# Scores and maxima of three 16-head attention layers issued as pairs of 64-row array tiles, key tiles in pairs, mask and maximum in one matmul

**Profiler page.** One profiled execution on the slowest core, in us unless ns is written; L12 is line 12 of the kernel. 1 busy time (PEld: TensorE's weight loads), 2 busy tenths in 40 slices (PEclk: granted clock), 3 DMA queues, 4 the chain that ended last, 5 costly groups with the idle time before them and its releaser, 6 DMA issues. The chain is left out here.

```text
span 2936.6 us, 53226 instructions
## 1 busy us (share of the span) xinstructions
PE 2668.3 (91%) x22817; PEld 1702.5 (58%) x22817; DVE 1313.6 (45%) x3437; ACT 879.9 (30%) x1462; POOL 229.6 (8%) x239
## 2 busy tenths in 40 slices
PE   3999989999899998999989999899998999999998
PEld 2556655566555665566655665556655566555665
DVE  4444453444534454244543436444363443634435
ACT  1233232332223322333223333233332332323323
POOL 3000020000200001000110001100020000200002
PEclk9999998999989998999989999999998999989999
DMA  2100000000100001000010000100001000010000
GB/s 88 35 22 2 30 4 34 22 2 30 37 1 22 2 30 37 1 22 1 30 37 1 22 1 30 37 22 1 30 1 37 22 2 30 1 37 22 2 30 2
DMA packets 19274, 59.93 MB, mean 20 GB/s; under 512 B 1538, under 2 KB 16127, under 8 KB 16640
## 3 DMA queue, kind: packets, MB, share of 16 engines
q1 hardware_dynamic: 19000, 56.08, 5.6%
HBM read 55.49 MB, written 0.46 MB: 19 GB/s over the span
## 5 line engine op out<-in xcount | busy, mean ns | idle before, releaser
L592 ACT ACTIVATE probs<-score,key_bias 128x448 f32<-128x448 f32 (+2 forms) x592 | 375.8, 635 | 560.7 <-PE score L1025 560.7
L1044 PE MATMUL accum<-probs,v 128*17 128x56 f32 (+2 forms) x12544 | 374.8, 228 | 5.9 <-ACT probs L592 4.8
L592 ACT ACTIVATE probs<-score 128x448 f32<-128x448 f32 (+1 forms) x384 | 208.9, 544 | 509.2 <-PE score L1020 509.2
L648 DVE TENSOR_REDUCE row_max<-proj 112x1 f32<-112x500 f32 x288 | 184.7, 674 | 355.5 <-PE proj L980 355.5
L1044 PEld LDWEIGHTS accum<-probs,v 128*17 128x17 f32 (+2 forms) x12544 | 182.1, 94 | 211.1 <-issue 199.3
L722 DVE COPY probs<-accum 128x224 f32<-128x224 f32 (+1 forms) x32 | 14.4, 450 | 586.1 <-PE accum L1044 586.1
L1025 PE MATMUL score<-q_hi,ones 4*128 4x448 f32 (+2 forms) x592 | 273.7, 462 | 0.0
L888 PE MATMUL score<-q_x,k_hi 128*128 128x448 f32 (+2 forms) x592 | 250.8, 424 | 0.0
L889 PE MATMUL score<-q_x,k_lo 128*128 128x448 f32 (+2 forms) x592 | 217.0, 367 | 0.0
L890 PE MATMUL score<-q_x,k_hi 128*128 128x448 f32 (+2 forms) x592 | 216.8, 366 | 0.0
L1025 PEld LDWEIGHTS score<-q_hi,ones 4*128 4x128 f32 (+2 forms) x592 | 104.8, 177 | 185.0 <-issue 185.0
(11 more groups left out here) (199 smaller groups left out, 4625.4 us busy)
## 6 DMA issues: line engine op xcount, KB each, us to landing
wmlp<-w_mlp_dram SPq DMA_DIRECT2D x16, 2048.0 KB, 8.9
raw<-ctx_dram SPq DMA_DIRECT2D x9, 1408.0 KB
rawmask<-mask_dram SPq DMA_DIRECT2D x9, 328.1 KB
wf<-w_f_dram SPq DMA_DIRECT2D x1, 2048.0 KB
wmlp<-w_kv_dram SPq DMA_DIRECT2D x1, 1664.0 KB
raw<-ctx_dram SPq DMA_DIRECT2D x9, 92.0 KB
rp<-rows_dram SPq DMA_DIRECT2D x1, 560.0 KB
q_hi<-mx_hi SPq DMA_DIRECT2D x33, 1.8 KB
```

What stands on the lines that cost most here:

```text
L592: nc.scalar.activation(probs[0:kt, j % NPR, :], score[0:kt, j % 4, 0:GW], ACT.Exp, bias=bias).then_inc(exp_done, 1)
L648: ins = nc.vector.tensor_reduce(row_max[:, p, h:h + 1], src, AX.X, ALU.max)
L1044: ins = mm(accum[32 * quad:32 * quad + hd + 1, c:c + w], vt[0:kn, t, h, :], probs[0:kn, j % NPR, i * w:(i + 1) * w], start=quad not in ope ...
```

**Old kernel.**

| What | Before |
| --- | --- |
| Median of three runs | 2948.24 us |
| Span of the profiled execution | 2936.6 us |
| PE busy | 2668.3 us, 91% |
| DVE busy | 1313.6 us, 45% |
| ACT busy | 879.9 us, 30% |
| POOL busy | 229.6 us, 8% |
| Exponential of the 16-head layers, ACT | x592, 375.8 us, mean 635 ns |
| Idle of ACT ahead of it | 560.7 us, released by PE |
| Read of VectorE's accumulator, one behind each masked maximum | x640, 89.7 us, mean 140 ns |

**Task.**

```python
# x: 8 x 56 x 256, ctx: 8 x 1500 x 256, all float32; per layer
q, k, v = split_heads(x @ Wq, ctx @ Wk, ctx @ Wv)
scores = einsum("bhld,bhsd->bhls", q, k) * scale + mask
attn = softmax(scores, axis=-1)
x = norm_or_gate(x, einsum("bhls,bhsd->bhld", attn, v) @ Wo)
```

**Modification.** In layers 1 to 3 the queries of four heads are spread over 64 rows instead of eight heads over 128, and every score or unit matmul becomes two of 64 rows, one on rows 0 to 63 and one on rows 64 to 127, that write to two PSUM banks. A score matmul has 224 columns instead of 448. The mask leaves the exponential's bias: a fourth matmul with a stationary tile of ones and masks (`om`, made on GpSimd once in a batch) adds mask and maximum together. In all layers key tiles are taken in pairs: one exponential covers two tiles, `probs` and `score` have two double-width slots instead of four, and values follow one pair later. Score units come in duos that fill two banks; those after the first group all use the two banks of `proj` as one slot, where before they took turns in them. In layer 0 one reduction covers both banks. The steps that made the bias are gone.

```diff
-    return ((0, 390), (390, 390), (780, 388), (1168, 388))
+    return ((0, 398), (398, 398), (796, 398), (1194, 398))
...
 def key_tiles(layer):
 
-    t = [(128 * i, 128) for i in range(NT - 1)] + [(128 * (NT - 1), LAST)]
-    return t + [(LK, LQ)] if layer == 2 else t
-
-
-BEFORE_MAX = (6, 3, 3, 3)
+    t = [(128 * i, 128) for i in range(NT)]
+    return t + [(LKP, LQ)] if layer == 2 else t
+
+
+def tile_pairs(layer):
+
+    t = list(enumerate(key_tiles(layer)))
+    return [t[i:i + 2] for i in range(0, len(t), 2)]
+
+
+SCORES_AHEAD = (3, 4, 5, 4)
...
-    return [("s", layer, p, h) for p in range(4 * group, 4 * group + 4) for h in range(len(units(layer)))]
+    return [("s", layer, w, h) for w in (2 * group, 2 * group + 1) for h in range(len(units(layer)))]
...
+def pairs_of(layer, duo):
+
+    if layer == 0:
+        return (2 * duo, 2 * duo + 1)
+    first = 4 * (duo // 2) + duo % 2
+    return (first, first + 2)
...
-        nt = len(key_tiles(layer))
-        span = nt - BEFORE_MAX[layer]
+        nt = len(tile_pairs(layer))
+        span = SCORES_AHEAD[layer]
         for t in range(nt):
             out.append(("t", layer, g, t))
             if t < span:
                 out += ahead[len(ahead) * t // span:len(ahead) * (t + 1) // span]
-            if ahead and t == span + (layer > 0):
+            if ahead and t == span:
...
-        diag_max = q0_hi[0:4, 0:8 * PAIR]
-        ones4 = sb("ones4", [4, 128], F32R)
-        one_row = rawmask[0:1, :]
-        one_bf = sb("one_bf", [33, 1], BF16)
+        turned = sb("turned", [PAIR, 2, 64])
+        less_max = q_x[:, 2 * GW:3 * GW].rearrange("p (g c) -> p g c", g=2)
...
 
                 n = unit_no[s]
-                return score[:, n % 4] if s[2] < 4 else proj[:, n % 2]
+                return score[:, 2 * (n % 2):2 * (n % 2) + 2] if s[2] < 2 else proj
 
             def slot_mates(s):
 
                 n = unit_no[s]
-                return [m for u, m in unit_no.items() if m < n and (u[2] < 4) == (s[2] < 4)
-                        and (n - m) % (4 if s[2] < 4 else 2) == 0]
+                return [m for u, m in unit_no.items() if m < n and (u[2] < 2) == (s[2] < 2)
+                        and (s[2] >= 2 or (n - m) % 2 == 0)]
 
             def max_before(s):
...
+                        if s[0] == "om":
+
+                            if looped:
+                                pool.wait_ge(exp_done, steps_before[4])
+                            nc.gpsimd.tensor_scalar(om[:, :], mask_b[:, :], om_sel[:, 0:1], om_sel[:, 1:2],
+                                                    ALU.mult, ALU.add).then_inc(om_ready, 1)
+                            pool.wait_ge(om_ready, 1)
+                            for n, r in enumerate((32, 96)):
+                                nc.gpsimd.tensor_copy(om[r:r + 1, :], mask_i[r:r + 1, :]).then_inc(om_ready, 1)
+                                pool.wait_ge(om_ready, n + 2)
...
-                            j = steps_before[l] + g * len(key_tiles(l)) + t
-                            kt = key_tiles(l)[t][1]
+                            j = steps_before[l] + g * len(tile_pairs(l)) + t
+                            pair = tile_pairs(l)[t]
+                            kt = pair[0][1][1]
                             act.wait_ge(step_ready, j + 1)
-                            if j >= NPR:
-                                act.wait_ge(pv_done, j - NPR + 1)
-                            bias = 0.0 if l == 0 else key_bias[0:kt, int(l == 2), t:t + 1]
-                            nc.scalar.activation(probs[0:kt, j % NPR, :], score[0:kt, j % 4, 0:GW], ACT.Exp,
-                                                 bias=bias).then_inc(exp_done, 1)
+                            if j >= 2:
+                                act.wait_ge(pv_done, j - 1)
+                            src = score[0:kt, 2 * (j % 2):2 * (j % 2) + 2, 0:GW]
+                            dst = probs[0:kt, j % 2, :].rearrange("p (b c) -> p b c", b=2)
+                            w = GW if len(pair) == 2 else GW // 2
+                            nc.scalar.activation(dst[:, :, 0:w], src[:, :, 0:w], ACT.Exp).then_inc(exp_done, 1)
...
-                        _, l, p, h = s
+                        _, l, w, h = s
                         n = unit_no[s]
-                        k, w = units(l)[h]
+                        k, kw = units(l)[h]
                         dve.wait_ge(unit_ready, n + 1)
-                        src = slot(s)[0:PAIR, 0:w]
+                        src = slot(s)[0:PAIR, :, 0:kw]
                         if l == 0:
-                            ins = nc.vector.tensor_reduce(row_max[:, p, h:h + 1], src, AX.X, ALU.max)
+                            ins = nc.vector.tensor_reduce(row_max[:, 2 * w:2 * w + 2, h:h + 1], src, AX.X, ALU.max)
                         else:
                             m = mask_i if l == 2 else mask_b
-                            ins = nc.vector.tensor_tensor_reduce(src, src, m[0:PAIR, k:k + w], 1.0, -3.0e38,
-                                                                 ALU.add, ALU.max, row_max[:, p, h:h + 1])
+                            for i, p in enumerate(pairs_of(l, w)):
+                                ins = nc.vector.tensor_tensor_reduce(src[:, i], src[:, i], m[0:PAIR, k:k + kw], 1.0,
+                                                                     -3.0e38, ALU.add, ALU.max,
+                                                                     row_max[:, p, h:h + 1])
...
-                            tt(diag_max[:, g * GW:(g + 1) * GW].rearrange("p (h c) -> p h c", h=4),
-                               chain[0:4, 0:PAIR].unsqueeze(1).broadcast_to([4, 4, PAIR]),
-                               vec("ident", None, 0, 4)[:, 0:4].unsqueeze(2).broadcast_to([4, 4, PAIR]),
+                            halves = row_max[:, 4 * g:4 * g + 4, 0:len(units(l))]
+                            nc.vector.tensor_reduce(turned[:, :, 1:3],
+                                                    halves.rearrange("p (r i) h -> p r i h", r=2), AX.X,
+                                                    ALU.max, negate=True).then_inc(max_ready, 1)
+                            dve.wait_ge(max_turned, max_no[s])
+                            tt(less_max[:, g, :].rearrange("p (i c) -> p i c", i=2),
+                               chain[:, 0:PAIR].unsqueeze(1).broadcast_to([128, 2, PAIR]),
+                               (sel2 if l == 2 else sel)[:, :].unsqueeze(2).broadcast_to([128, 2, PAIR]),
                                ALU.mult).then_inc(max_rows, 1)
...
-                        for g in range(2):
-                            ins = tt(q_x[:, g * GW:(g + 1) * GW].rearrange("p (h q) -> p h q", h=8),
-                                     qh[:, g * LQ:(g + 1) * LQ].bitcast(F32).unsqueeze(1).broadcast_to([128, 8, LQ]),
-                                     vec("hm").unsqueeze(2).broadcast_to([128, 8, LQ]), ALU.mult)
-                        return ins
+                        return tt(q_x[:, 0:GW].rearrange("p (g h q) -> p g h q", g=2, h=4),
+                                  qh[:, 0:w].bitcast(F32).rearrange("p (g q) -> p g q", g=2).unsqueeze(2)
+                                  .broadcast_to([128, 2, 4, LQ]),
+                                  hm4[:, :].unsqueeze(1).unsqueeze(3).broadcast_to([128, 2, 4, LQ]), ALU.mult)
...
-                        o = bank[0:PAIR, 0:w]
-                        if l == 0:
-                            q = q0_hi[0:120, p * PAIR:(p + 1) * PAIR]
-                            mm(o, q, k0_hi[0:120, c:c + w], start=True, stop=False)
-                            ins = mm(o, q, k0_lo[0:120, c:c + w], start=False, stop=True)
-                        else:
-                            ins = mm(o, q_x[:, p * PAIR:(p + 1) * PAIR], k_hi[:, p // 4, c:c + w],
-                                     start=True, stop=True)
+                        for i, p in enumerate(pairs_of(l, duo)):
+                            o = bank[0:PAIR, i, 0:w]
+                            if l == 0:
+                                q = q0_hi[0:120, p * PAIR:(p + 1) * PAIR]
+                                mm(o, q, k0_hi[0:120, c:c + w], start=True, stop=False)
+                                ins = mm(o, q, k0_lo[0:120, c:c + w], start=False, stop=True)
+                            else:
+                                g, r = duo // 2, 64 * i
+                                x = g * 4 * LQ + (duo % 2) * PAIR
+                                ins = mm(o, q_x[r:r + 64, x:x + PAIR], k_hi[r:r + 64, g, c:c + w],
+                                         start=True, stop=True)
...
-                        if j - steps_before[l] >= 4:
-                            pe.wait_ge(exp_done, j - 3)
-                        o = score[0:kn, j % 4, 0:GW]
-                        if l == 0:
-                            q = q0_hi[0:122, g * GW:(g + 1) * GW]
-                            mm(o, k0_hi[0:122, k:k + kn], q, start=True, stop=False)
```

(162 more changed lines are left out.)

44 lines of the change are left out of this document (22 added, 22 removed).

**Predicted.** TensorE was taken to set the pace in 16-head attention before, VectorE to limit the first group after. The terms 2948 - 310 + 70 - 15 + 25 were given as about 2740 us, range 2650 to 2930.

**Outcome.** Slower: a run takes 6.0% more time than it did.

The kernel after takes 3135.03 us, the median of four runs (3112.80 to 3167.49), against 2948.47 us for the kernel before. The ratio is 1.0604, 95% interval 1.0536 to 1.0672: it is slower by 6%, where a gain of 7% was forecast. That layer 0 stays at half clock in all eight batches is shown for this execution alone.

What follows compares the result with a forecast made beforehand.

Steps and rivals of the forecast that it cites:

- the two array halves run side by side: 16-head layers: a pair of 224-wide matmuls takes about 0.11 us, a tile pair 1.6 to 1.7 us against 2.84.
- The counter-case: 16-head layers: loads of the halves go one after the other at 0.11 us each, so a score pair costs 0.22 us.
- VectorE would limit the first group of a 16-head layer, and the gain be about 310 us: Some 2.1 us per duo limits the first group; a layer takes 26 us against 38, over 24 layers about 310 us.
- layer 0 would wait in 72 steps: Layer 0: the single slot exposes a doubled reduction, about 1.2 us plus handover against 0.67, in 72 steps, costing 100 us.
- The 30 us that pairing was to give back: Layer 0: fewer mode changes give back 30 of the 100 us lost.
- the narrower query spread would save 15 us: The narrower spread of the queries saves 15 us.
- a lower clock would cost perhaps 25 us: Gaps with a lower granted clock cost perhaps 25 us.
- The strongest way to the other side: Serial half loads: 16-head layers gain only some 25 us, layer 0 loses 70, about 2990 us; chance of slower 0.19.
- The sum itself: Whole kernel: 2948 - 310 + 70 - 15 + 25, given as about 2740 us.

**Why the prediction was wrong.**

The main cause of the slowdown: in layer 0, of two maximum units in a row (each fills both banks of one slot, a "duo") the second waits 1.29 us for VectorE to read the slot, 72 times in a launch, and with these waits TensorE's granted clock, which is at 0.50 (1.2 GHz) when a batch enters the layer, does not return to 1.00 (2.4 GHz) anywhere in it. The forecast had put what the clock costs at some 25 us. In the profiled execution layer 0's attention takes 1088 us, all of it at half clock, instead of 619 us with 56 at half clock. With the changed kernel's paired order kept and the maxima in single banks by turns, so that the waits all but vanish, layer 0 takes 579 us and the kernel 2629 us instead of 3135.

Point by point:

- **That the two array halves run side by side** was right. A pair of 64-row, 224-column matmuls starts every 0.11 us, and a step of two key tiles takes 1.60 us where 1.6 to 1.7 was estimated. The counter-case, loads one after the other, would have shown 0.22 us. The Trainium skill ("TensorE: Matmul & The Clock Gate", section "Part 3: Packing small matmuls — row/col tiling") says that loads overlap running matmuls when they go to another row group; the trace agrees, with those 0.11 us.
- **That VectorE would limit the first group of a 16-head layer, and the gain be about 310 us** was right in kind and a little high. From the first to the last values matmul these layers fell from 871 to 604 us, 267 us in the profiled executions; with layer 0 alone put back the kernel took 2662.5 us, 281 less than before. A layer went from 36.3 to 25.2 us on average, 11.1 less, where the forecast took 38 and 26, and 24 times 12 is 288, not 310.
- **That layer 0 would wait in 72 steps** was right: the trace has 72 waits of up to 1.3 us, 93 us in all, against the 100 forecast. The 30 us that pairing was to give back there fit the version with pairs and without waits, 579 us against 619, though part of these 40 us is clock (10 instead of 56 us at 0.50).
- **That the narrower query spread would save 15 us** does not show: with layer 0 alone put back, all that lies outside the attention stretches took 1445 us against 1447.
- **That a lower clock would cost perhaps 25 us** is the step that failed. It was an afterthought, priced as some dips behind some gaps. Layer 0 lost 469 us, of which the waits themselves explain 83 (64 of the 72 lie in that stretch). Against the version with pairs and without waits it is 509 us, so some 425 us are work done at half rate (509 - 83, with the difference in the form of the maxima in it). The row that warned was there: the kernel before enters layer 0 at half clock too, in a stretch with a granted clock of 0.60, and the clock rises there between steps with maxima, just where the change put its waits. I had seen the throttled stretches only as a fixed cost, not as a state that must be left.
- **The strongest way to the other side** named serial loads and 2990 us. That mechanism did not occur; the time came out on that side, and beyond it, for another reason.
- **The sum itself** is off by a little: 2948 - 310 + 70 - 15 + 25 is 2718, not 2740.

What shows that the waits are at fault:

- With only layer 0 put back, 64-row tiles and all else kept, the kernel took 2662.5 us. So neither those tiles nor the new mask matmul is at fault.
- The kernel before, with nothing changed but that its later units in layer 0 wait for one slot, went from 2944 to 3386 us. Its waits are 0.77 us each and 111 us in all. In the profiled execution the one batch that came in at full clock took 90.5 us for layer 0, the seven that came in at half clock 98 to 144, of which three never left it.
- Moving one duo between the two tiles of a pair, with the same matmuls but the two tiles' scores and values by turns, cut the wait to 0.17 us, and the kernel took 2698 us.
- Putting both duos in a row again in that version brought 2876 and 2954 us, not 3135. There the tiles' scores and values took turns, and the clock did come back between whiles, at least once in every batch. This is the cleanest pair, one edit apart: the waits cost that version 165 us in layer 0, at most 93 of them waiting.
- The full loss was seen only with waits and paired order together. With pairs and without waits the kernel took 2629 us and lost nothing; but the form and place of the maxima changed there too, and the clock was up again at the latest 4 us behind the first values matmul, so what paired steps without maxima do at the low clock was not tried without waits.

Left open: why 32 us of work without a gap, the end of layer 0, did not raise the clock, while the same kind of stretch ran at 1.00 when it was entered at 1.00. The traces narrow it down. In the seven profiled kernels the clock rose 49 times inside layer 0, each time during a 500-column matmul of the maxima or at most 2.9 us behind one. In the steps more than 3 us behind a maximum matmul the engine spent 921 us at 0.50, 557 of them in the kernel after, and the clock never rose, with single and with paired tiles, and also where no wait was near. So the low end of the layer is what such steps did in every kernel that entered them low, and that suggests, without showing it, why the waits weigh so much: they stand in the steps with maxima, the ones in which the clock rose in the other kernels. Why in those and not in the others stays open. The Trainium skill (the same page, "Part 1: The HAM clock gate") says that the throttled state is the default and that activity releases it. The trace agrees that dense stretches release it, but shows also that a stretch in which the profile calls TensorE fully busy need not: 32.00 of 32.00 us busy at 0.50.

**What to carry to other kernels.**

When a change shares a buffer that used to alternate, price its waits twice: once as waiting, and once as what they do to TensorE's clock in that stretch. Look in the windows view at which clock the stretch is entered; if it is entered low, find the steps in which the clock rises today; waits of a microsecond placed in them can cost the factor of two on everything behind them. A cheap remedy is order: put other matmuls between two users of the same slot, which here took the kernel from 3135 to 2698 us.

**What the runs showed of the hardware.**

- With waits of only 0.77 us, one in about 5 us in the steps with maxima, the granted clock stayed at 0.50 through 144 us in three batches, came back after 21 to 107 us in four, and in the batch that was entered at 1.00 it held 1.00 through the same waits. What the clock does in such a stretch depended on the level at which it was entered.
- Waits of 1.29 us did throw it down: with both duos in a row and the tiles by turns it fell 12 times in layer 0, 11 of them within 0.4 us behind a wait.
- The low level outlasted the waits by at least 32 us in the kernel after (all eight batches) and 39 us in the kernel before with one slot (three batches of eight), with TensorE busy all the time.
- In layer 0 of all seven profiled kernels the clock rose only during or within 3 us behind the 500-column matmuls of the maxima, 49 times, and never in the 921 us at 0.50 that lay farther behind one.
- Two 64-row, 224-column matmuls with a load each start every 0.11 us as a pair, where one 128-row matmul of 448 columns starts every 0.20 us. Full-height loads with 56-column matmuls behind them start 0.11 us apart, too, so the loads of the two halves overlap; whether loads or columns set the 0.11 us of the pair is not told apart.
